# Order of the copies, loads and row statistics at the start of a fused attention and experts kernel

**Profiler page.** The page is one execution under the profiler, slowest core; times in us unless marked ns, Lnnn a source line. Parts: engine busy times, 40 slices in busy tenths (PEclk is TensorE's granted clock), DMA queues, the critical chain, the costliest instruction groups (busy, mean ns, idle before and its releaser), DMA issues.

```text
span 839.1 us, 19059 instructions
## 1 busy us (share of the span) xinstructions
PE 718.0 (86%) x5819; PEld 449.7 (54%) x5820; DVE 558.0 (66%) x1179; ACT 409.2 (49%) x782; POOL 321.3 (38%) x297
## 2 busy tenths in 40 slices
PE   3199999999995979969999999999938999757775
PEld 2167667767663645636666666656524444334443
DVE  5478888888875765423333333336797999989895
ACT  4158888888784534325555555542302000026664
POOL 2736656566662067200000000044592786013332
PEclk9599999999997689989999999999989999759998
DMA  9733232323300034201211111162200000000001
GB/s 305 250 114 101 90 95 82 106 87 84 87 21 20 1 117 147 83 20 51 63 50 62 50 63 50 51 228 69 65 10 7 26 25 20 0 1 6 26 25 45
DMA packets 47151, 58.75 MB, mean 70 GB/s; under 512 B 6658, under 2 KB 40194, under 8 KB 46852
## 3 DMA queue, kind: packets, MB, share of 16 engines
q1 hardware_dynamic: 44036, 49.81, 19.3%
q0 software_dynamic: 3072, 8.39, 3.0%
HBM read 36.42 MB, written 16.52 MB: 63 GB/s over the span
## 4 chain that ended last, share of the span: by engine, by line
PE 62%; DVE 18%; issue 10%; ACT 6%; DVEq 2%; DMA 1%; ACTq 1%; POOL 1%; SPq 0%; POOLq 0%
PE ps L1631 9%; PE ps L1503 6%; PE ps L1504 6%; PE ps L1505 6%; PE ps L1560 5%; PE ps L1561 4%; PE ps L1562 4%; PE ps L1432 2%; DVE smax L1039 2%; PE ps L1572 2%; PE ps L1434 2%; PE ps L1447 2%; PE ps L1448 2%; PE ps L1416 2%; ACT probs L811 2%
## 5 line engine op out<-in xcount | busy, mean ns | idle before, releaser
L671 POOL TENSOR_TENSOR plo<-probs,phi 128x512 f16<-128x512 f32 x96 | 115.0, 1208 | 79.5 <-ACT probs L811 78.8
L1156 DVE SCALAR_TENSOR_TENSOR act<-ps,sil 128x512 f32<-128x512 f32 x71 | 49.0, 691 | 139.2 <-ACT sil L840 139.2
L720 POOL DMA_INDIRECT xnorm<-y_rows,pos x32 | 30.6, 956 | 236.7 <-DMA y_rows<-ys 211.9
L840 ACT ACTIVATE sil<-ps 128x512 f32<-128x512 f32 x71 | 42.4, 597 | 113.5 <-PE ps L1562 63.2
L1039 DVE TENSOR_REDUCE smax<-ps 128x4 f32<-128x512 f32 x128 | 85.8, 682 | 15.5 <-PE ps L1434 15.4
L808 ACT ACTIVATE phi<-ps 128x512 f16<-128x512 f32 x128 | 77.6, 606 | 33.2 <-PE ps L1448 31.9
L1631 PE MATMUL ps<-kv,toep 128*128 128x512 f32 x192 | 85.2, 606 | 9.8 <-DVEq L413 9.2
L811 ACT ACTIVATE probs<-ps 128x512 f32<-128x512 f32 x128 | 77.3, 604 | 1.5 <-POOL plo L671 1.4
L1160 DVE TENSOR_TENSOR alo<-act,ahi 128x512 f16<-128x512 f32 x71 | 52.8, 744 | 30.5 <-ACT ahi L846 30.5
L846 ACT ACTIVATE ahi<-act 128x512 f16<-128x512 f32 x71 | 44.7, 629 | 52.8 <-DVE act L1156 52.8
L1432 PE MATMUL ps<-mqk,c 128*128 128x512 f16 x128 | 50.5, 394 | 21.2 <-issue 16.8
(11 more groups left out here) (243 smaller groups left out, 2004.6 us busy)
## 6 DMA issues: line engine op xcount, KB each, us to landing
wstage<-in_experts SPq DMA_DIRECT2D x32, 384.0 KB, 3.2
xs<-x_rows SPq DMA_DIRECT2D x39, 128.0 KB, 2.0
y_rows<-ys SPq DMA_DIRECT2D x39, 128.0 KB, 1.7
x_rows<-zeros SPq DMA_DIRECT2D x3, 1280.0 KB, 12.9
wstage<-in_experts SPq DMA_DIRECT2D x16, 192.0 KB, 2.5
ctxT<-in_ctxT SPq DMA_DIRECT2D x8, 256.0 KB, 2.6
qst<-qhi SPq DMA_DIRECT2D x16, 128.0 KB
kT<-in_ctxT SPq DMA_DIRECT2D x1, 2048.0 KB, 8.0
```

The costliest lines, as they stand in the source:

```text
L671: pool.tensor_tensor(plo[:, tr % 4, :], probs[:, tr % 2, :], phi[:, tr % 4, :], ALU.subtract).then_inc(plo_ready[0], 1)
```

**Starting point.**

| what | value |
|---|---|
| median of 3 runs | 843.95 us (842.89 to 844.18) |
| the profiled execution's own time | 841.07 us |
| its span | 839.1 us |
| TensorE busy | 718.0 us (86%) |
| VectorE busy | 558.0 us (66%) |
| ScalarE busy | 409.2 us (49%) |
| GpSimd busy | 321.3 us (38%) |

**Reference program.**

```python
x = x + tanh(g_xattn[0]) * L0_xattn(layernorm(x), ctx, causal_mask, padding_mask, ...)  # 32 heads of 8, 8 key groups
x = x + tanh(g_ffn[0]) * moe(layernorm(x))       # 8 experts, top 2, and a shared expert
x = x + tanh(g_xattn[1]) * long_convolution(ctx, ctx, layernorm(x))
x = x + tanh(g_ffn[1]) * ffn(layernorm(x))       # hbitlinear twice

def weight_quant(w):                             # ternary weights of the last block
    scale = clip(mean(abs(w)), 1e-5)
    return clip(round(w / scale), -1.0, 1.0) * scale
```

**Modification.** Keys are projected ahead of queries for the first pair, and their copies are issued ahead of the expert and ternary weight loads. The zero fill of x_rows is split into 8 parts, one at step 12 of each pair. The absolute sums of the last block's weights move from ahead of the first score to step 9 of the first pair, their mean and scale to step 11, the first rounding pass to step 12 (on ScalarE, was GpSimd) and the other two to step 14 (on VectorE, were GpSimd). The row statistics of the other 14 sequences stay where they were, without a wait for the weights' mean in their midst.

```diff
--- before.py
+++ after.py
@@ -35,7 +35,7 @@
 EW1 = KC * 2 * INTER
 EW = EW1 + (INTER // P) * D
 BLK = (B * S * TOPK + E * (P - 1)) // P
-FILL = 10
+FILL = 5
 EARLY = 8
 WCH = EW // 4
 GT = 4
@@ -131,6 +131,7 @@
          (15, "turn", -1), (15, "v", None), (16, "out", -1)]
 PLACED = 16 * (SLOTS + 4)
 PROJ = [what for _, what, rel in ORDER if rel is None]
+START = ["x", "k", "q", "v"]
 PAIRS = B // 2
 
 
@@ -144,7 +145,7 @@
 
 
 INDEX = {}
-for _what in PROJ:
+for _what in START:
     INDEX[_what, 0] = len(INDEX)
 FIRST = {}
 for _j in range(PAIRS + 1):
@@ -526,16 +527,6 @@
                 sp.dma_start(dst, src).then_inc(kv_weights_loaded, 16)
             sp.dma_start(mask8[:].bitcast(U32), t["mask"]).then_inc(mask_loaded, 16)
             sp.dma_start(X[:, 2:B, :], x_in[:, 2:B, :]).then_inc(x_loaded, 16)
-            for dst, src in ((gates[:], t["gates"]), (wo[:], chunks(t["wo"])),
-                             (tern32[:, 0, :].rearrange("p (c n) -> p c n", c=KC), chunks(t["wup"])),
-                             (tern32[:, 1, :].rearrange("p (c n) -> p c n", c=F2 // P), chunks(t["wdown"]))):
-                sp.dma_start(dst, src).then_inc(setup_loaded, 16)
-            load_w(0, 0, wstage)
-            load_w(1, 1, wstage)
-            sp.wait_ge(filled, 2)
-            for n in range(0, BLK, FILL):
-                sp.dma_start(x_rows.rearrange("(n p) d -> p n d", p=P)[:, n:min(n + FILL, BLK), :],
-                             zeros[:].unsqueeze(1).to_broadcast([P, min(FILL, BLK - n), D])).then_inc(zero_rows, 16)
 
             def pack_k(idx):
 
@@ -543,11 +534,14 @@
                 for slot, part in enumerate((khi, khi, klo)):
                     sp.dma_start(kst[slot:P:SLOTS, :, :], part[0:G * HD, :]).then_inc(k_packed, 16)
 
-            def place(par, packed):
+            def place_q(par):
 
                 for slot, part in enumerate((qhi, qlo, qhi)):
                     sp.dma_start(qst[par][slot:P:SLOTS, :, :, :], part[:]).then_inc(placed, 16)
                 sp.dma_start(qst[par][MAX_ROW:P:GROUP_ROWS, :, :, :], zeros[0:16, :].bitcast(F16)).then_inc(placed, 16)
+
+            def place_k(par, packed):
+
                 sp.wait_ge(k_packed, packed + 16 * (SLOTS - 1))
                 for q in range(4):
                     at_q = slice(q * GROUP_ROWS, (q + 1) * GROUP_ROWS)
@@ -556,7 +550,16 @@
             sp.wait_ge(filled, 10)
             sp.wait_ge(kst_clear, 1)
             pack_k(INDEX["k", 0])
-            place(0, 0)
+            place_k(0, 0)
+            sp.wait_ge(small_free, INDEX["q", 0] + 1)
+            place_q(0)
+            load_w(0, 0, wstage)
+            load_w(1, 1, wstage)
+            for dst, src in ((gates[:], t["gates"]),
+                             (tern32[:, 0, :].rearrange("p (c n) -> p c n", c=KC), chunks(t["wup"])),
+                             (tern32[:, 1, :].rearrange("p (c n) -> p c n", c=F2 // P), chunks(t["wdown"])),
+                             (wo[:], chunks(t["wo"]))):
+                sp.dma_start(dst, src).then_inc(setup_loaded, 16)
 
             def pair(j, jr):
                 def max_rows(b, u, par, idx):
@@ -569,7 +572,12 @@
                     if s == 11 and jr + 1 < PAIRS:
                         if jr > 0:
                             sp.wait_ge(st_done, j * 16)
-                        place((jr + 1) % 2, (j + 1) * (16 * (SLOTS - 1)))
+                        place_q((jr + 1) % 2)
+                        place_k((jr + 1) % 2, (j + 1) * (16 * (SLOTS - 1)))
+                    if s == 12 and jr < PAIRS:
+                        blocks = FILL if jr + 1 < PAIRS else BLK - FILL * (PAIRS - 1)
+                        sp.dma_start(x_rows.rearrange("(n p) d -> p n d", p=P)[:, bass.ds(j * FILL, blocks), :],
+                                     zeros[:].unsqueeze(1).to_broadcast([P, blocks, D])).then_inc(zero_rows, 16)
                     for what, rel, idx, i in items_at(j, jr, s):
                         if what == "max":
                             max_rows(2 * j + rel, rel % 2, (2 * jr + rel) // 2 % 2, idx)
@@ -672,15 +680,6 @@
 
             mask_qk(0, 0)
             mask_qk(1, 1)
-
-            pool.wait_ge(mean_done, 2)
-            for i in range(2):
-                w = tern32[:, i, :]
-                pool.tensor_scalar(w, w, winv[:, i:i + 1], MAGIC, ALU.mult, ALU.add).then_inc(tern_ready, 1)
-                pool.wait_ge(tern_ready, 3 * i + 1)
-                pool.tensor_scalar(w, w, MAGIC, 1.0, ALU.subtract, ALU.min).then_inc(tern_ready, 1)
-                pool.wait_ge(tern_ready, 3 * i + 2)
-                pool.tensor_scalar(wtern[:, i, :], w, -1.0, None, ALU.max).then_inc(tern_ready, 1)
 
             def pair(j, jr):
                 for s in range(16):
@@ -778,19 +777,25 @@
                 else:
                     a.activation(khi[:], M[:, 0:2 * S], ACT.Copy).then_inc(hi_ready, 1)
 
-            for what in PROJ:
+            for what in START:
                 split(what, 0, 0, INDEX[what, 0], INDEX[what, 0])
                 if what == "x":
                     wq_high()
-                if what == "q":
+                if what == "k":
                     a.wait_ge(mask_loaded, 16)
                     a.activation(mask[:], mask8[:], ACT.Copy, scale=MASKED).then_inc(act_setup, 1)
-            a.wait_ge(setup_loaded, 64)
-            a.activation(gates[:], gates[:], ACT.Tanh).then_inc(act_setup, 1)
-            for i in range(2):
-                if i:
-                    a.wait_ge(act_setup, 5)
-                a.activation(trash[:], tern32[:, i, :], ACT.Abs, accum_out=wsum[:, i:i + 1]).then_inc(act_setup, 1)
+            def weight_sums():
+                a.wait_ge(setup_loaded, 64)
+                a.activation(gates[:], gates[:], ACT.Tanh).then_inc(act_setup, 1)
+                for i in range(2):
+                    if i:
+                        a.wait_ge(act_setup, 5)
+                    a.activation(trash[:], tern32[:, i, :], ACT.Abs, accum_out=wsum[:, i:i + 1]).then_inc(act_setup, 1)
+
+            def weight_steps():
+                a.wait_ge(mean_done, 2)
+                for i in range(2):
+                    a.activation(tern32[:, i, :], tern32[:, i, :], ACT.Identity, scale=winv[:, i:i + 1], bias=c32[:, C_MAGIC:C_MAGIC + 1]).then_inc(tern_ready, 1)
 
             def pair(j, jr):
                 for s in range(16):
@@ -800,6 +805,10 @@
                     for what, rel, idx, i in items_at(j, jr, s):
                         if what in PROJ:
                             split(what, (jr + 1) % 2, j + 1, idx, i)
+                    if jr == 0 and s == 9:
+                        weight_sums()
+                    if jr == 0 and s == 12:
+                        weight_steps()
                     te, tr = j * 16 + (s - LAG_T), jr * 16 + s - LAG_T
                     if 0 <= tr < B * G:
                         a.wait_ge(st_done, te + 1)
@@ -981,7 +990,7 @@
             def finish(what, par, p, pr, idx, i):
 
                 M = small_bank(i)
-                v.wait_ge(hi_ready, p * len(PROJ) + PROJ.index(what) + 1)
+                v.wait_ge(hi_ready, p * len(PROJ) + (PROJ if pr else START).index(what) + 1)
                 if what == "x":
                     v.scalar_tensor_tensor(xlo[:], M, XS, xhi[:], ALU.mult, ALU.subtract).then_inc(small_free, 1)
                 elif what == "q":
@@ -995,18 +1004,28 @@
 
             v.tensor_copy(kst[:].rearrange("p t s -> p (t s)"), c32[:, C_LESS:C_LESS + 1].to_broadcast([P, 4 * S])).then_inc(kst_clear, 1)
             v.wait_ge(filled, 10)
-            for what in PROJ:
+            for what in START:
                 finish(what, 0, 0, 0, INDEX[what, 0], INDEX[what, 0])
                 if what == "x":
                     wq_low()
             v.wait_ge(x_loaded, 16)
             row_stats(2, B - 2)
             row_means(2, B - 2)
-            v.wait_ge(mean_done, 1)
-            ch.link(v.tensor_scalar(wscale[:], ps[:, 4, 0:2], EPS_Q, None, ALU.max))
-            v.reciprocal(winv[:], wscale[:]).then_inc(mean_done, 1)
             rsqrt(2, B - 2)
             v.scalar_tensor_tensor(shift[:, 2:B], mv[:, 2:B, 0], -1.0, rstd[:, 2:B], ALU.mult, ALU.mult).then_inc(shift_ready, 1)
+
+            def weight_scales():
+                v.wait_ge(mean_done, 1)
+                ch.link(v.tensor_scalar(wscale[:], ps[:, 4, 0:2], EPS_Q, None, ALU.max))
+                v.reciprocal(winv[:], wscale[:]).then_inc(mean_done, 1)
+
+            def ternary():
+                for i in range(2):
+                    v.wait_ge(tern_ready, i + 1)
+                    ch.step(v.tensor_scalar(tern32[:, i, :], tern32[:, i, :], MAGIC, 1.0, ALU.subtract, ALU.min))
+                ch.wait()
+                for i in range(2):
+                    ch.step(v.tensor_scalar(wtern[:, i, :], tern32[:, i, :], -1.0, None, ALU.max))
 
             def pair(j, jr):
                 for s in range(17):
@@ -1043,6 +1062,10 @@
                         v.wait_ge(whi_done, j * 4 + k + 1)
```

(21 more changed lines are left out.)

**After the run.** The edit saved 1.1% of the run time.

The changed kernel took 834.2 us (median of 4 runs, 832.14 to 836.92) where the kernel before took 844.07 (842.89 to 846.23): ratio 0.9892, 95% interval 0.9852 to 0.9932. In a later session on one chip it took 834.68 us against 841.98: ratio 0.9924, interval 0.9906 to 0.9941. It is faster by 7 to 10 us.

A forecast was written before the change was run, and what follows sets the result against it. The wait ahead of the first score was taken to bound the kernel, its copies issued behind zero fills and weight loads. The sum was 843.95 - 11.4 gained at the start + 3.5 lost = 836.0 us, range 832.5 to 840.

The forecast's parts named there:

- two of its terms: First pair: first row maximum 11.4 us earlier at the start, and 3.5 us lost to the moved ternary work.
- The main cause of the gain: Before the first score: key and query copies issued only from 25.08 us, behind 12.42 us of zero fills and weight loads.
- The gain at the start: First row maximum comes near 27.6 us instead of 38.97, a gain of 11.4 us.
- The step that failed: Before the first maximum: VectorE's row statistics, 4.66 + 1.04 + 4.1 us from about 17.5, end about 27.5.
- The score itself: Start of the first pair: first score near 24 us, after copies that follow the projections, instead of 37.92.
- What was given back: Steps 9 to 14 of the first pair: ternary work moved from GpSimd loses 3.5 us, its two delays partly overlapping.
- The mechanism: First pair: ScalarE's rounding, about 2.1 us, ahead of the second exponential; VectorE's four passes, about 4 us, between row maxima.
- the fills cost nothing inside the pairs: Every pair: zero fills of 640 KB meet a DMA share of about 0.3 and cost nothing.
- The way to the other side that was named: Fills hold back the row maxima copy 1.5 us or more in 8 pairs, 12 us: about 848 us; slower had 0.02.

The follow-up runs named there:

- second trace: Trace of the changed kernel run once more without an edit, on one chip in the later session: 834.68 us against 841.98, ratio 0.9924.
- first trace: Trace of the changed kernel, all of the change against the kernel before, from its first measurement: 834.2 us against 844.07, ratio 0.9892.

**Why the prediction was right in its sum and wrong in two of its terms.**

The prediction was 836.0 us, from a start 11.4 us earlier less 3.5 us given back in the first pair. Measured were 834.2 and 834.7 us, inside the range of 832.5 to 840. Two terms missed, and they offset each other: that the sum came out so near is luck in part. The lead below is by how much an event starts earlier than in the kernel before.

**The main cause of the gain, forecast and shown.** The zero fill of the expert rows, 5.1 MB, stood ahead of the small copies that place keys and queries, and the first score needs these copies. With only the fills moved into the 8 pairs, the kernel before went from 841.98 to 832.48 us. With only the fills put back, the changed kernel went from 834.68 to 847.65 us. The fills are worth 9.5 to 13 us; all the rest of the change together is worth nothing or less: 2.2 us slower by the medians with the fills moved (832.48 to 834.68, not clear of noise), 5.7 us slower with them in place (841.98 to 847.65, clear of it).

**The gain at the start was too small in the forecast: 11.4 us expected, 14.1 measured.** The step that failed is that the row statistics end at about 27.5 us and hold back the first row maximum. They ended at 24.45 us, and the maximum started at 24.86, held by TensorE. The forecast let them start at 17.5, from where the last projection could be expected, and took 4.1 us for the short operations of the reciprocal root, as the trace before seemed to show. Both were too much. The statistics started at 16.00, where VectorE had last waited 0.34 us for the load of the other rows, and the root and the shift took 2.7 us (21.78 to 24.45). The faster query projection of this trace, of which more below, is not the reason: with the ternary passes of VectorE left out, that projection ran at the slower rate almost to its end, and the statistics still started at 16.45: the forecast had the projections end later than they do at either rate. The score itself was forecast near 24 and came at 23.81.

**What was given back was too small as well: 3.5 us expected, 5.2 to 9.0 lost in the changed kernel's two traces by the last maximum.** The mechanism was right as far as it went: late ternary passes between the exponentials and the maxima. From the first transposed score on, the changed kernel lost 3.8 to 5.8 us in the traces (leads of 10.9 and 12.5 us there, 5.1 and 8.8 at the last maximum). With VectorE's late passes left out and ScalarE's cut to two columns it lost 0.3 us over the same stretch and is 3.4 us faster by the median and 5.8 by the ratio. The forecast named no price for the clock of TensorE: it stood at 0.50 for 6.8 us between 30 and 60 us in both traces of the changed kernel and never in the trace without the passes, and in the second trace this is 1.4 us of the loss (the same work of TensorE took 5.88 us there and 4.44 at the full clock).

The sum had no term either for the stretch ahead of the first transposed score, where the copied row maxima are first used. The loads of gates, ternary weights and output weights, 1.3 MB, are issued right behind the first placement, and the third piece of the expert weights queues behind them: it landed after 4.06 to 5.38 us in three traces instead of the usual 3.2 to 3.3 (ScalarE waited 2.48 us for it in the changed kernel's first trace, 0.87 in the second), and 3.0 us of lead were gone at the first transposed score even without late passes (14.5 to 11.5). In the kernel before with only the fills moved those loads lie far ahead, and the lead there falls only from 10.2 to 9.4. But this piece is not all of the loss: with only VectorE's passes left out, ScalarE did not wait for it at all, and still 2.1 us of lead went (14.2 to 12.1), while the next pair's query projection stood on the chain with its matmuls 0.21 us apart, 0.11 in the kernel before. Neither cause was tried by itself.

**That the fills cost nothing inside the pairs was right.** In the changed kernel's second trace the lead is 8.8 us at the row maximum of the third step of the second pair (61.61 and 52.83) and 8.8 at the last maximum of the eighth, with seven more fills in between. The way to the other side that was named, a held-back copy of the row maxima in every pair, did not show. In the changed kernel's first trace the lead is 4.9 and 5.1 us at the same two places.

**What to carry to other kernels.**

Here a bulk transfer that nothing reads for a long time did harm by where it stood in the queue, not by its bytes: put such a transfer behind the small transfers that start the critical chain, and spread it out. Price a change part by part: here one part carries the gain, and the parts that bring the first maximum another 4 us forward (28.73 to 24.86) lose them again by the end, in part by moving work from GpSimd, for which nothing waited, onto engines that stand on the chain. A lead at the start of a pipeline is worth what is left of it at the end of the first full round; read it at several events.

**What the runs showed of the hardware.**

**The same projection ran at two rates, which the granted clock does not show.** Before the change TensorE was idle from 9.9 to 11.97 us, and its query projection shows these rows in the timeline:

```profile
12.16 0.42 PE L1368 MATMUL ps<-xhi,wqhi 128*128 128x256 f16 x1
12.37 0.42 PE L1369 MATMUL ps<-xlo,wqhi 128*128 128x256 f16 x1
```

After the change the key projection in f32 fills the gap, and in the first trace the same matmuls read

```profile
12.08 0.27 PE L1391 MATMUL ps<-xhi,wqhi 128*128 128x256 f16 x1
12.19 0.27 PE L1392 MATMUL ps<-xlo,wqhi 128*128 128x256 f16 x1
```

They start 0.21 us apart before and 0.11 after, though the granted clock reads 1.00 in both windows. The Trainium skill's page "TensorE: Matmul & The Clock Gate", section "Wait — 56ns, not 53.3ns?", gives N columns at 1.2 GHz as the distance of starts while the array is cold and N at 2.4 GHz and about 2.5 ns once warm. By that rule 256 columns are 213 and 109 ns, an estimate from the page's figures, and both traces agree.

The filled gap goes with an earlier turn to the faster rate, but not with one fixed moment. With the gap empty (the kernel before, and the same with the fills moved) the whole query projection has its starts 0.21 us apart. With it filled, the turn comes at the projection's start in two traces, after three matmuls in the second trace of the changed kernel (near 12.5 us), near 13.4 us with the fills put back and near 14.5 us with VectorE's passes left out.

In the first pair the granted clock fell to 0.50, the level of 1.2 GHz, in other steps from trace to trace (42.86 to 44.86 us in the first trace of the changed kernel, 36.97 to 38.97 in the second, each time after TensorE had waited). Between 30 and 60 us it stood there for 6.8 us in both, so the length of these stretches does not explain the 3.7 us of lead between the two traces; 1.6 of them are the longer wait of ScalarE for the third piece of the expert weights (2.48 against 0.87 us).

**VectorE's passes were slower beside GpSimd.** In the second trace of the changed kernel:

```profile
43.76 1.29 DVE L1025 TENSOR_SCALAR tern<-tern 128x1024 f32<-128x1024 f32 x2
45.08 2.26 DVE L1028 TENSOR_SCALAR wtern<-tern 128x1024 f16<-128x1024 f32 x2
```

and GpSimd's timeline in the same trace:

```profile
42.15 1.16 POOL L679 TENSOR_TENSOR plo<-probs,phi 128x512 f16<-128x512 f32 x1 [7.58 <-ACT probs L820]
45.38 2.97 POOL L679 TENSOR_TENSOR plo<-probs,phi 128x512 f16<-128x512 f32 x2 [2.07 <-ACT probs L820]
```

With VectorE's passes left out, the same two operations of GpSimd read

```profile
45.88 2.27 POOL L679 TENSOR_TENSOR plo<-probs,phi 128x512 f16<-128x512 f32 x2 [2.07 <-ACT probs L821]
```

VectorE's first two passes ran with GpSimd idle and took 1.29 us; in the first trace, where GpSimd worked beside them, the same two took 2.25. GpSimd's two operations took 2.97 us beside VectorE's passes (3.22 in the first trace) and 2.27 without them. So each takes longer beside the other.

Of VectorE's short operations on 14 columns, two took 0.90 and 0.91 us in the kernel before, beside GpSimd's ternary passes, and 0.17 after, which is what the forecast had too much for them (4.1 - 2.7 us). The eight that follow from 27.19 us on took 0.17 even beside GpSimd's pass of 3.65 us (26.08 to 29.73). In the kernel before with only the fills moved, where the row statistics hold back the first maximum, the same two (0.91 and 0.89 us) stand on the chain: work on GpSimd for which nothing waits was not quite free there. The Trainium skill's page "SBUF — State Buffer", section "SBUF: two separate sides", tells of a port pair on which an instruction of GpSimd and some of VectorE's lock each other out for a whole instruction; the traces agree in that both engines lose time side by side, but the short operations that ran at 0.17 us beside one long pass show no such wait, and no run here took GpSimd's work away to try it.
